# Fused audio tower on eight cores: fewer TensorE fillers, a rounding copy moved, four output transfers, new engine orders and PSUM banks

**Profile.** One profiled execution on the slowest core, in us unless ns is written; L12 is line 12 of the kernel. 1 busy time (PEld: TensorE's weight loads), 2 busy tenths in 40 slices (PEclk: granted clock), 3 DMA queues, 4 the chain that ended last, 5 costly groups with the idle time before them and its releaser, 6 DMA issues.

```text
span 48.1 us, 1091 instructions; the slowest of 8 cores (46.9 to 48.1 us)
## 1 busy us (share of the span) xinstructions
PE 40.1 (83%) x267; PEld 30.5 (63%) x267; DVE 36.0 (75%) x144; ACT 23.9 (50%) x69; POOL 12.8 (27%) x37
## 2 busy tenths in 40 slices
PE   0499999799489946999999999999999999888300
PEld 0233454278227727789997999999986999547100
DVE  0878006576799999999999998797998899961700
ACT  1900000302999993826869419899617222366200
POOL 1681000000029952144000055000000786830000
PEclk9999999999999999999999999999999999999996
DMA  0197699996000000000000000000000000000093
GB/s 0 37 227 63 176 292 297 211 254 132 26 7 7 0 14 0 0 0 0 7 0 0 0 0 0 0 0 0 14 0 0 7 0 0 7 0 0 0 365 125
DMA packets 2298, 2.73 MB, mean 57 GB/s; under 512 B 226, under 2 KB 1778, under 8 KB 2292
## 3 DMA queue, kind: packets, MB, share of 16 engines
q1 hardware_dynamic: 2260, 2.64, 21.6%
q0 software_dynamic: 32, 0.02, 1.0%
HBM read 2.07 MB, written 0.59 MB: 55 GB/s over the span
## 4 chain that ended last, share of the span: by engine, by line
PE 73%; issue 9%; DVE 7%; ACT 3%; DVEq 0%; ACTq 0%
PE psum L1021 11%; PE psum L1008 10%; PE psum L983 8%; PE psum L988 8%; PE psum L954 5%; PE psum L997 4%; PE psum L979 4%; PE psum L970 4%; PE psum L1013 3%; PE psum L1000 3%; PE psum L1003 3%; PE psum L1017 2%; DVE result L696 2%; PE psum L992 2%; PE psum L958 2%
## 5 line engine op out<-in xcount | busy, mean ns | idle before, releaser
L1021 PE MATMUL psum<-warm 128*128 128x512 bf16 x21 | 7.2, 483 | 1.8 <-DVE warm L583 1.8
L343 POOL TENSOR_TENSOR rstd<-var,minus_half 128x1 f32<-128x1 f32 x6 | 3.4, 577 | 13.9 <-DVE var L624 13.9
L1008 PE MATMUL psum<-mix,q_ch 97*128 97x224 f32 (+1 forms) x24 | 5.2, 356 | 0.1
L1021 PEld LDWEIGHTS psum<-warm 128*128 128x128 bf16 x21 | 2.2, 114 | 4.4 <-issue 3.5
L350 POOL TENSOR_TENSOR rstd<-var,minus_half 128x2 f32<-128x2 f32 (+1 forms) x4 | 2.5, 638 | 8.0 <-DVE var L675 8.0
L1008 PEld LDWEIGHTS psum<-mix,q_ch 97*128 97x128 f32 (+1 forms) x24 | 4.3, 190 | 0.4 <-issue 0.4
L983 PE MATMUL psum<-w_hi,yt 128*128 128x416 f32 x12 | 4.0, 372 | 0.0
L436 ACT ACTIVATE seg_p<-seg_p 128x192 f32<-128x192 f32 x2 | 0.7, 355 | 6.1 <-DVE seg_p L609 6.1
L988 PE MATMUL psum<-yt,w_hi 128*96 128x384 f32 x12 | 3.6, 352 | 0.1
L983 PE MATMUL psum<-w_lo,yt 128*128 128x416 f32 x9 | 3.2, 351 | 0.0
L979 PE MATMUL psum<-w_hi,yt 128*128 128x416 f32 x6 | 2.3, 378 | 1.0 <-DVE yt L630 1.0
(11 more groups left out here) (121 smaller groups left out, 107.9 us busy)
## 6 DMA issues: line engine op xcount, KB each, us to landing
x_tok<-x_tok_dram SPq DMA_DIRECT2D x2, 288.0 KB, 7.7
w_raw<-w_first_dram SPq DMA_DIRECT2D x1, 304.0 KB, 8.8
x_ch<-x_ch_dram SPq DMA_DIRECT2D x1, 288.0 KB, 7.5
out<-result SPq DMA_DIRECT2D x1, 288.0 KB, 2.5
x_ch<-x_ch_dram SPq DMA_DIRECT2D x1, 192.0 KB, 2.6
out<-result SPq DMA_DIRECT2D x1, 192.0 KB, 2.2
wp_ext<-wp_t_dram SPq DMA_DIRECT2D x1, 168.0 KB, 6.7
rest_raw<-w_second_dram SPq DMA_DIRECT2D x1, 152.0 KB, 8.6
```

What stands on the lines that cost most here:

```text
L343: nc.gpsimd.tensor_tensor(rstd1[b][:, t:t + 1], var1[b][:, t:t + 1], minus_half[:, t:t + 1], ALU.pow).then_inc(rstd1_done, 1)
L1008: last = nc.tensor.matmul(out_ps(b, t), q_ch[b][0:k, g, t * P:(t + 1) * P], mix[b][0:k, g, :], start=(g == 0), stop=(g == 1))
L1021: nc.tensor.matmul(bank(free_bank)[:, 0:4 * P].rearrange("p (r c) -> p r c", c=P), still, still.unsqueeze(1).to_broadcast([P, 4, P]), star ...
```

**Old kernel.**

- time, median of 3: 49.69 us (49.55 to 49.9)
- time of the profiled execution: 49.66 us
- span on the core shown (core 0, the slowest): 48.1 us
- spans of the eight cores: 46.9 to 48.1 us
- mean granted clock of the cores: 0.967 to 0.997
- busy: PE, DVE, ACT, POOL: 40.1, 36.0, 23.9, 12.8 us

**Reference program.**

```python
# h: 16 batches x 384 kept tokens (every second of 750, padded) x 192 channels
xs = x.reshape(B, -1, 128, 192)[:, :, ::2, :]                 # segments of 64 kept tokens
attn = softmax(einsum('bnqd,bnkd->bnqk', xs, xs) / sqrt(192))
h = einsum('bnqk,bnkd->bnqd', attn, xs).reshape(B, -1, 192)

y = layernorm(h)
q, k, v = y @ Wq.T + bq, y @ Wk.T + bk, y @ Wv.T + bv         # 12 heads of 16
q, k = softmax(q, over the head's channels), softmax(k, over the tokens)
kv = einsum('bhnd,bhne->bhde', k, v) / sqrt(16)
h = h + einsum('bhnd,bhde->bhne', q, kv) @ Wp.T + bp

z = layernorm(h)                                               # fast feed-forward, a tree of depth 11
logits = z @ weights_in.T                                      # 21 nodes; each step goes left or right by the sign
h = h + (gelu(logits on the path) as coefficients) @ weights_out
```

**Modification.** The fillers around the first scores go from 6, 4 and 6 to 3, none and 3; two more groups go from 1 and 4 to 2 and 4, and one filler is added near the end. The copy that rounds the second rows of the query and value weights, which stood on VectorE after the third normalised tile, is made by ScalarE, and VectorE makes the repeat of those rows in its place, between the first and second normalised tile; GpSimd forms the low half of the query and value columns first and of the key columns later. The mask building moves behind the identity and the first deviations. The results leave in four transfers rather than three. Several small operations change engine, and the lists of all engines and the PSUM banks are new.

```diff
@@ PSUM banks (all of them new; three shown)
-        S_BANK = (3, 6)
-        YT_BANKS = ((2, 5, 6), (4, 5, 7))
-        QV_BANKS = ((3, 1, 6), (3, 4, 0))
+        S_BANK = (5, 0)
+        YT_BANKS = ((2, 5, 7), (1, 7, 0))
+        QV_BANKS = ((0, 2, 3), (4, 1, 2))
@@ transfers
+            sp.wait_ge(result_done_vector, 2)
+            sp.dma_start(out[:, 0, 0:NT - 1, :], result[0][:, 0:NT - 1, :]).then_inc(stored, 16)
+            sp.wait_ge(result_done_vector, 3)
+            sp.dma_start(out[:, 0, NT - 1, :], result[0][:, NT - 1, :]).then_inc(stored, 16)
             sp.wait_ge(result_done, 1)
-            sp.wait_ge(result_done_vector, 2)
-            sp.dma_start(out[:, 0, :, :], result[0][:, :, :]).then_inc(stored, 16)
-            sp.wait_ge(result_done, 2)
-            sp.wait_ge(result_done_vector, 3)
+            sp.wait_ge(result_done_vector, 4)
             sp.dma_start(out[:, 1, 0:NT - 1, :], result[1][:, 0:NT - 1, :]).then_inc(stored, 16)
-            sp.wait_ge(result_done_vector, 4)
+            sp.wait_ge(result_done_vector, 5)
             sp.dma_start(out[:, 1, NT - 1, :], result[1][:, NT - 1, :]).then_inc(stored, 16)
@@ GpSimd
-            fill_mask()
-            pool.wait_ge(mask_filled, 1)
-            cut_mask_below()
...
             first_deviations(0, 2)
+            fill_mask()
+            pool.wait_ge(mask_filled, 1)
+            cut_mask_below()
             pool.wait_ge(rest_high_done, 1)
-            low_second_weights(K_COLUMNS)
-            pool.wait_ge(rest_high_done, 2)
             low_second_weights(QV_COLUMNS)
+            pool.wait_ge(mask_cut, 1)
+            cut_mask_above()
             pool.wait_ge(var1_done, 4)
             first_deviations(1, 0)
             pool.wait_ge(var1_done, 5)
             first_deviations(1, 1)
+            pool.wait_ge(rest_high_done, 2)
+            low_second_weights(K_COLUMNS)
...
@@ ScalarE
+            act.wait_ge(seg_rz_done, 1)
+            tokens(0, 0)
+            act.wait_ge(s_shifted, 2)
+            exponentials(1)
+            act.wait_ge(seg_rz_done, 3)
+            tokens(0, 2)
             act.wait_ge(w_a_loaded, 16)
             round_first_weights(QV_COLUMNS)
-            act.wait_ge(s_shifted, 2)
-            exponentials(1)
-            act.wait_ge(seg_rz_done, 2)
-            tokens(0, 1)
-            act.wait_ge(seg_rz_done, 3)
-            tokens(0, 2)
-            round_first_weights(K_COLUMNS)
             act.wait_ge(seg_pt_done, 2)
             blocks(1)
             act.wait_ge(w_b_loaded, 16)
+            round_second_weights(K_COLUMNS)
+            round_second_weights(QV_COLUMNS)
             act.wait_ge(rest_loaded, 16)
-            round_rest(K_COLUMNS)
-            repeat_second_weights(QV_COLUMNS)
             round_rest(QV_COLUMNS)
@@ VectorE
-            def round_second_weights(columns):
-                nc.vector.tensor_copy(w_hi[0:B0, 1, columns], rest_raw[0:B0, columns])
+            def repeat_second_weights(columns):
+                nc.vector.tensor_copy(w_hi[B0:P, 1, columns], rest_raw[0:B0, columns])
...
             normalise(0, 0)
-            dve.wait_ge(w_high_a_done, 2)
-            low_first_weights(K_COLUMNS)
+            dve.wait_ge(w_b_loaded, 16)
+            repeat_second_weights(QV_COLUMNS)
             dve.wait_ge(h_done, 4)
             segment_sums(1, 0)
             dve.wait_ge(rstd1_done, 2)
             normalise(0, 1)
+            dve.wait_ge(rstd1_done, 3)
+            normalise(0, 2)
             dve.wait_ge(h_done, 5)
             segment_sums(1, 1)
-            dve.wait_ge(rstd1_done, 3)
-            normalise(0, 2)
-            dve.wait_ge(w_b_loaded, 16)
-            round_second_weights(QV_COLUMNS)
             dve.wait_ge(h_copied, 3)
             first_statistics(1, 0)
@@ TensorE
             pe.wait_ge(warm_built, 1)
-            keep_warm(7, 6)
+            keep_warm(7, 3)
             pe.wait_ge(x_ch_first_loaded, 16)
             scores(0, 0)
-            keep_warm(7, 4)
             pe.wait_ge(x_ch_loaded[0], 16)
             scores(0, 1)
             scores(0, 2)
-            keep_warm(7, 6)
+            keep_warm(7, 3)
             pe.wait_ge(seg_exp_done, 1)
             pe.wait_ge(ident_built, 1)
             transpose_exponentials(0)
             pe.wait_ge(x_ch_loaded[1], 16)
             scores(1, 0)
+            pe.wait_ge(w_in_centred, 1)
+            transpose_router()
             scores(1, 1)
             scores(1, 2)
-            pe.wait_ge(w_in_centred, 1)
-            transpose_router()
...
-            keep_warm(5, 1)
+            keep_warm(7, 2)
             pe.wait_ge(seg_exp_done, 2)
             transpose_exponentials(1)
-            keep_warm(6, 4)
+            keep_warm(7, 4)
...
             transpose_coefficients(0, 0)
-            carry_residual(1, 2)
+            keep_warm(3, 1)
```

More of the change, by code:

```diff
@@ L122, in bank @@
             return psum[:, i * BANK:(i + 1) * BANK]
-        S_BANK = (3, 6)
-        SEG_PT_BANK = (4, 5)
-        H_BANKS = ((4, 1, 7), (1, 3, 4))
-        ROUTER_BANK, WP_ROUTER_BANK = 7, 7
-        YT_BANKS = ((2, 5, 6), (4, 5, 7))
-        K_BANKS = ((2, 0), (7, 2))
-        K_TOK_BANKS = ((5, 5), (4, 2))
-        QV_BANKS = ((3, 1, 6), (3, 4, 0))
[L133 to L138, removed]
+        S_BANK = (5, 0)
+        SEG_PT_BANK = (4, 3)
+        H_BANKS = ((1, 6, 2), (0, 1, 6))
+        ROUTER_BANK, WP_ROUTER_BANK = 6, 4
+        YT_BANKS = ((2, 5, 7), (1, 7, 0))
+        K_BANKS = ((5, 6), (7, 5))
+        K_TOK_BANKS = ((3, 6), (7, 5))
+        QV_BANKS = ((0, 2, 3), (4, 1, 2))
+        KV_BANK = (0, 0)
+        MIX_BANK = (6, 2)
+        Q_CH_BANKS = ((4, 1), (0, 6))
+        OUT_BANKS = ((4, 3, 4), (5, 0, 1))
+        COEF_BANKS = ((6, 1), (3, 1))
+        FFN_BANKS = ((7, 0, 2), (5, 4, 6))
         def s_ps(b):
@@ L390, in _ @@
             pool.wait_ge(q_rsum_done, 1)
+            normalise_queries(0, 0)
             normalise_queries(0, 1)
-            normalise_queries(0, 0)
-            pool.wait_ge(var2_done, 1)
+            pool.wait_ge(q_rsum_done, 2)
+            normalise_queries(1, 0)
+            pool.wait_ge(h2_router_done, 3)
+            first_steps(0)
             second_deviations(0, 0)
-            pool.wait_ge(steps_taken, 1)
-            third_steps(0)
             pool.wait_ge(steps_taken3, 1)
@@ L399, in _ @@
             pool.wait_ge(steps_taken4_gpsimd, 1)
+            deepest_nodes(0)
             left_path(0)
[L401 to L407, removed]
+            pool.wait_ge(deepest_done_gpsimd, 1)
+            later_steps(0)
+            pool.wait_ge(left_done, 1)
+            pool.wait_ge(later_done_gpsimd, 1)
             last_node(0)
@@ L410, in _ @@
             first_steps(1)
-            pool.wait_ge(steps_taken_gpsimd, 1)
-            pool.wait_ge(steps_taken2, 2)
-            third_steps(1)
+            second_deviations(0, 1)
             pool.wait_ge(var2_done, 3)
             second_deviations(1, 0)
+            pool.wait_ge(left_begun, 1)
+            longer_left_path(1)
             pool.wait_ge(var2_done, 4)
@@ L431, in round_second_weights @@
             def round_second_weights(columns):
-                nc.scalar.activation(w_hi[0:B0, 1, columns], rest_raw[0:B0, columns], ACT.Copy).then_inc(w_high_b_done, 1)
+                nc.scalar.activation(w_hi[0:B0, 1, columns], rest_raw[0:B0, columns], ACT.Copy)
             def repeat_second_weights(columns):
@@ L508, in _ @@
             tokens(1, 2)
-            round_second_weights(K_COLUMNS)
+            round_first_weights(K_COLUMNS)
+            round_rest(K_COLUMNS)
             act.wait_ge(wp_ready, 1)
-            mix_bias(0)
             mix_bias(1)
@@ L530, in _ @@
             values(0, 2)
+            act.wait_ge(k_neg_done, 1)
+            key_exponentials(0, 0)
+            act.wait_ge(k_neg_done, 2)
+            key_exponentials(0, 1)
             act.wait_ge(k_tok_done, 1)
             keys_by_token(0, 0)
-            act.wait_ge(k_neg_done, 2)
-            key_exponentials(0, 1)
+            act.wait_ge(q_shifted, 4)
+            values(1, 0)
+            act.wait_ge(q_shifted, 5)
+            values(1, 1)
             act.wait_ge(k_tok_done, 2)
             keys_by_token(0, 1)
-            act.wait_ge(q_shifted, 5)
-            values(1, 1)
             act.wait_ge(k_neg_done, 3)
@@ L602, in low_first_weights @@
             def low_first_weights(columns):
-                nc.vector.tensor_tensor(w_lo[:, 0, columns], w_raw[:, 0, columns], w_hi[:, 0, columns].bitcast(F32), ALU.subtract)
-            def round_second_weights(columns):
-                nc.vector.tensor_copy(w_hi[0:B0, 1, columns], rest_raw[0:B0, columns])
+                nc.vector.tensor_tensor(w_lo[:, 0, columns], w_raw[:, 0, columns], w_hi[:, 0, columns].bitcast(F32), ALU.subtract).then_inc(w_low_a_done, 1)
+            def repeat_second_weights(columns):
+                nc.vector.tensor_copy(w_hi[B0:P, 1, columns], rest_raw[0:B0, columns])
```

(178 more changed lines are left out.)

120 lines of the change are left out of this document (57 added, 63 removed).

**Forecast.** TensorE was taken to bound the kernel from the first projection, whose start VectorE sets. Gains of 0.9, 0.3 and at most 0.1 us, minus 0.3, gave about 1.0 us: 48.7 us, range 47.8 to 50.2.

**Effect.** Change in run time: +4.3%.

The changed kernel took 51.73 us in the median of four runs (51.43 to 52.06) against 49.73 us for the kernel before: a ratio of 1.043, with a 95% interval of 1.031 to 1.054. It is slower by 2.0 us. A ratio compares only executions in the faster of two states in which a chip runs the same program, so it can differ a little from the quotient of the medians.

What follows compares the result with a forecast made beforehand.

Steps and rivals of the forecast that it cites:

- TensorE limits from the first projection on: From the first projection at 18.40 us: TensorE busy 12.49 of the following 12.6 us, so time moves mainly with that stage's start.
- the prediction's two terms for it: Ahead of the first projection: 0.9 us from VectorE's copy; 0.3 us from the second batch's exponentials and a tidier first-tile chain.
- taking out the early fillers costs nothing: Between the first scores: removing four fillers frees up to 1.64 us, little reaching the projections; no cost in the sum.
- the strongest way to the other side: Before the projections: fewer fillers delay TensorE's quick rate, projections 1 to 2 us late, end near 50.5; slower chance 0.21.
- 0.9 us of VectorE's copy would be saved: Ahead of the first projection: the 1.23 us copy beside GpSimd's subtractions is replaced by one about a microsecond earlier, gaining 0.9.
- the end gains up to 0.1 us by four transfers: At the kernel's end: the four result transfers take at most 0.1 us off.
- 0.3 us are lost in the full stage: Behind the first projection: key columns' weight work moves where VectorE has only 0.8 us of room, costing 0.3 us.

**Why the prediction was wrong.**

The prediction was 48.7 us (47.8 to 50.2); the kernel took 51.73 rather than 49.73. The main cause is that TensorE ran at its lower clock, 1.2 GHz, until 13.7 to 15.2 us, by core, rather than 4.7 to 7.3 us, because the fillers around the first scores had been cut: put back alone, they shortened the mean span of the cores, which had grown by 1.83 us, by 1.01 us. Of the 1.83 us some 0.85 lay ahead of the first projection, 0.47 in the middle of the kernel (to the last attention product) and 0.53 at its end. The forecast gain failed too, since the collision of VectorE and GpSimd only moved: it cost about as much as before. Undone one after another in the changed kernel, the fillers took it from 1.043 to 1.033 of the kernel before, GpSimd's later subtraction to 1.013, and the end's orders to 49.65 us beside 49.85.

**That TensorE limits from the first projection on, so that the moment of that projection decides: only in part.** In the changed kernel TensorE was busy for 21.38 of the 21.80 us behind it. In the mean of the cores the first projection came 1.12 us later, counted from the first segment value, or 0.85 us later counted from the start, and 1.83 us of span were lost. The rest was lost behind it, 0.47 in the middle and a net 0.53 at the end, for whose new orders the prediction had no term. Nor is an earlier start handed on. With the early fillers back and GpSimd's subtraction made to wait for the third normalised tile, the first projection came 0.96 us earlier than in the kernel before, where the prediction's two terms for it add up to 1.2; but the last attention product came only 0.09 us earlier.

**That taking out the early fillers costs nothing (no term in the sum): wrong, and this was the costliest step.** The fillers were priced by the time that they occupy (1.64 us, of which a load would eat most) and not by what they do to the work behind them. The same six matmul instructions of the segment values took 1.22 us before and 2.30 after, and the later fillers started 0.43 us apart rather than 0.22. With only its early fillers cut, the kernel before became 1.7% slower; put back alone in the changed kernel they shortened the step from the first segment value to the first projection by 1.01 us. The prediction did name this as the strongest way to the other side, with 50.5 us and a fifth of the chances, but its range ended at 50.2. The evidence for more stood in the trace of the kernel before: four fillers at 0.41 us each and then six at 0.245, with TensorE at work almost without a break since 1.8 us. The changed plan breaks that stretch: three fillers, a pause, the first scores, and then another pause of up to 1.75 us until the next load. Breaks are not the whole of it, though. From 5.5 to 13.5 us the changed kernel's slowest core had TensorE busy for 7.67 of 8.00 us, with scores and segment values rather than fillers for most of it, and stayed slow until 15.2. Which of the removed fillers matter, the first three, the four between the scores or the last three, was not tried. The Trainium skill has the direction of it, in its page "TensorE: Matmul & The Clock Gate", section "Part 1: The HAM clock gate": "the default state is throttled, and activity releases the throttle." The trace agrees, with 512 columns in 0.43 us ahead of the change of pace and 0.22 behind it.

**That 0.9 us of VectorE's copy would be saved: the copy was freed, the gain was not.** The copy fell from 1.23 to 0.37 us. But GpSimd's subtraction, now one piece of 1.05 us at 17.66, met the third normalised tile instead, which took 1.39 us rather than 0.57. Copy and tile together took 1.80 us before and 1.76 after, so the collision cost about what it had cost, and its 0.9 us were a gain that didn't come rather than a loss. With GpSimd made to wait for that tile, it took 0.37 us, and TensorE's wait of 0.88 us ahead of its transpose went. The prediction looked at what stood beside the copy at its new place, and not at what would stand beside the subtraction at its own. The Trainium skill's page "SBUF — State Buffer", section "SBUF: two separate sides", says that a VectorE operation in a two-port mode and a GpSimd operation take a shared pair of ports by turns, each for a whole instruction, and that the one that starts first gets it. The tile's 1.39 us beside a subtraction of 1.05 agree with the turns, against 0.37 us without one. That the first to start holds the pair is not borne out by the changed kernel's records, which have the tile begin at 17.44 and GpSimd at 17.66, though spans on GpSimd are rough.

**The two slips seem to feed each other.** With the fillers back and the collision left in, TensorE's pause beside the collision (2.18 us busy in 3.5) was followed on one core of eight by a granted clock of 0.50 through its first projections, and the time fell by 1.0% where the mean span fell by 2%. With the collision taken out as well, no core fell there and the time fell by another 2%. Taken out while TensorE still started slow, it showed no gain in time at all. That the pause brought the fall is likely but not shown: the other seven cores had the same pause and kept the clock.

**That the end gains up to 0.1 us by four transfers: no gain shows, and the end's new orders had no term.** With four transfers and the end's orders of before (fillers and GpSimd put right as well), the part behind the last leaf product took 3.30 us against 3.69, but the part ahead of it 5.56 against 5.10: together 8.86 against 8.79 in the kernel before. What costs is the new orders, 0.53 us net in the changed kernel. They lengthen the part ahead of the last leaf product by 1.29 us: two leaf products that ran side by side in 0.59 us now stand apart with 0.56 and 0.59, and VectorE waits for one of them and copies its tile before it weights the last coefficients. With the end's orders back, that step fell by 0.83 to 0.85 us, and the whole end by 0.55 and 0.52, in two pairs of runs.

**That 0.3 us are lost in the full stage: right in kind, too small.** It was 0.47 us, and 0.9 in the runs whose projections started earlier than in the kernel before. That it is the key columns' weight work, as the prediction had it, was not tried, nor any other of the moved operations or the new PSUM banks. The chain of the changed kernel leaves TensorE between 35.53 and 38.78 us and runs through VectorE's additions, statistics and its copy of the mixing matrix, where the chain of the kernel before stays on TensorE; that is a reading of the trace, not a test.

**What to carry to other kernels.**

Price a filler by what it does to the work that follows: compare the same instruction's duration ahead of and behind the moment at which TensorE becomes quick, and multiply by what stands in between. When an operation is moved away from a collision, look again at what now stands beside its partner, since the partner still needs the same microsecond. Before counting an earlier start as a gain, ask whether the stage behind it will hand it on. And when a change touches every list, write a term for each stage up to the last transfer, even where the description names only the first.

**What the runs showed that was not expected.**

The clock that the profile prints did not show the slow start. These are two stretches of the changed kernel on its slowest core: from the first batch's later scores to the last segment value ahead of the fillers at 13.25 us, and the part of it with the second batch's scores and the segment values (length, busy time of each engine, granted clock, DMA):

```profile
5.50:13.50 8.00, 7.67 (x55) 5.43 (x56) 3.09 (x11) 1.25 (x4) 0.00 (x0) 1.00 0.75 202
9.10:13.50 4.40, 4.40 (x34) 3.81 (x34) 1.68 (x6) 0.89 (x3) 0.00 (x0) 1.00 0.58 147
```

Both read 1.00, while the fillers at 13.25 us started 0.43 us apart; in these traces only a fall after the first rise reads 0.50. The spacing of identical matmuls told the pace where the printed clock didn't.

The clock can also fall inside the end. On core 7 of the changed kernel (busy time in two stretches):

```profile
41.00:44.80 3.80, 3.39 (x17) 1.85 (x15) 2.70 (x18) 1.75 (x7) 1.82 (x4) 1.00 0.01 2
44.80:47.00 2.20, 2.19 (x9) 1.20 (x7) 0.72 (x2) 0.64 (x3) 0.00 (x0) 0.50 0.39 134
```

Its last leaf product started at 46.5 us; on core 4, which began its projections at the same 18.2 us and kept the clock, at 45.9. It is not peculiar to the changed kernel: core 4 of the kernel before reads 0.50 from 44.5 us on, but there TensorE had 0.01 us of work left.

```profile
44.50:46.50 2.00, 0.01 (x1) 0.00 (x0) 0.47 (x2) 0.11 (x1) 0.00 (x0) 0.50 0.63 232
```

A longer end leaves more work behind such a fall; whether the small products that stand apart bring it on was not tried.
